# Zeros ahead of the first matmuls, two butterflies moved forward, and another division of the last norm and its stores in an eight-core transformer layer

## The chip, the cores and the metric

The kernel runs on the 8 cores of one Trainium2 chip, as one program with different inputs. Cores 0 to 3 lie on one die, 4 to 7 on the other. The time is that of the slowest core, in microseconds on the device, and the value of a kernel is the median of its runs.

## The reference

The layer is attention, a norm, a gated feed-forward block with a Walsh-Hadamard transform inside it, and a second norm. There are 2 batches of 4096 tokens with 2048 features, 16 query heads of 128 that share one key and one value head, and a hidden size of 8192. Cut to what matters:

```python
q = (x @ Wq.T + bq).reshape(B, T, 16, 128)
k, v = x @ Wk.T + bk, x @ Wv.T + bv          # one head for all 16
attn = softmax(where(s < t, q @ k.T / sqrt(128), -1e30)); attn[row 0] = 0
x = layernorm(x + (attn @ v).reshape(B, T, D) @ Wo.T + bo)
h = silu(x @ W1.T) * (x @ W3.T)
h = fwht(h)                                   # over all 8192, divided by sqrt(8192)
x = layernorm(x + h @ W2.T)
```

Both norms have no weights: `(x - mean) / sqrt(var + 1e-5)`.

## The kernel before

Each core computes 1024 tokens of one batch, as 8 tiles of 128 tokens. The program is written engine by engine: five functions, `tensor`, `vector`, `scalar`, `gpsimd` and `sync`, each list one engine's instructions in order, and semaphores alone join them. Nothing is scheduled by a planner: an instruction that waits stops all that stands behind it on its engine.

The stages, by TensorE (PE):

1. *Queries, keys, values.* `sync` loads x and the weights of heads 0 to 3 in 16 chunks, each of 128 input features (L972). PE goes chunk by chunk: in each it does two matmuls of 512 columns for each of the four heads (L401 to L404), which fill all eight PSUM banks. Head 4 (L405, `q_head`) writes the banks of head 0, so it waits until ScalarE and VectorE have copied head 0 out (`q_out`), and it waits for its weights, which `gpsimd` issues once chunk 12 has landed (L911).
2. *Attention* tile by tile, with the output projection beside it, then the first norm.
3. *The hidden layer.* 128 units of 32 matmuls. For each, ScalarE makes the silu, VectorE multiplies (L765), PE multiplies by a 128 x 128 Hadamard matrix (`h128`, L526) and ScalarE copies the result out (`hid_out`). The transform across the 64 tiles of hidden features is made of butterflies on VectorE between the units: `eight`, `four` and, last, `two` (L728), each of which is a subtract (L737) and an add (L738).
4. *Down projection.* Two halves of tokens, four quarters of the output columns: 8 passes (`ps_`) over 64 blocks (`i`) for 4 token tiles (`tt`), each a matmul of 512 columns (`down`, L549). W2 comes in 256 pairs of blocks through 16 buffers, loaded by `sync` (L1026). The first blocks of a half wait for `two`, by the semaphore `vLast`. The last blocks of each pass go tile by tile, so that the tiles end one after another: 4 of them, and 16 in the last pass.
5. *Second norm and stores.* `quarter` on VectorE adds a finished piece to the residual (L780) and takes its statistics (L782). In passes 3 and 7 `normalise` follows for each tile: VectorE aggregates (L789), ScalarE computes the reciprocal deviation by Ln and Exp (L891, L893), VectorE the bias (L792), and then both normalise 1024 of the 2048 columns (L794, L896). Tiles 0 to 3 are stored whole by `gpsimd` (L962). Of tiles 4 to 7 `gpsimd` stores the half that ScalarE made (L965) and `sync` the other (L1031). At their ends `gpsimd` and `sync` wait for their stores.

The order of the tail is what stands in this loop on VectorE and in the matching one on ScalarE:

```python
            for ps_ in range(8):
                for tt in range(4):
                    quarter(ps_, tt)
                    if ps_ == 3 or ps_ == 7:
                        normalise(4 * (ps_ // 4) + tt)
```

All matmuls are recorded at one line, L349, and the instructions that open and close the program at L48.

Of the kernel before, what the change touches and what calls it, by code (L numbers as in the profile page):

```python
# [16 lines left out]
DC = D // 128  # L17
# [7 lines left out]
def build_program():  # L25
# [22 lines left out]
    with stack:  # L48
# [38 lines left out]
        dOUT = [sem("dOUT%d" % i) for i in range(8)]  # L87
        dOUTR = [sem("dOUTR%d" % i) for i in range(4)]
# [15 lines left out]
        vV = sem("vV")  # L104
        vInit = sem("vInit")
# [15 lines left out]
        vNB2 = sem("vNB2")  # L121
# [10 lines left out]
        sRs2 = sem("sRs2")  # L132
        sNM2 = sem("sNM2")
# [207 lines left out]

        def heads(t):
            return t.rearrange("p (h x) -> p h x", h=4)


        def tensor(e):
# [202 lines left out]
            def down(ps_, i, tt):  # L549

                th, pair = ps_ // 4, 32 * ps_ + i // 2
                if ps_ % 4 == 0 and tt == 0 and i % 4 == 0:
                    e.wait_ge(vLast, 16 * th + i // 4 + 1)
                e.wait_ge(dW2[pair % NW2], 16 * (pair // NW2 + 1))
                if i == 0 and ps_ > 1:
                    e.wait_ge(vD, 4 * (ps_ - 2) + tt + 1)
                d = mm(pb[d_bank(ps_, tt)][:], vb(out_tile(i, th) + tt * 256, 128),
                       w2b[pair % NW2][:, i % 2 * 512:i % 2 * 512 + 512], i == 0, i == 63)
                if tt == 3 and i % 2 == 1:
# [19 lines left out]


        def vector(e):
            e.memset(vP3[:, :, 128:129], 1.0).then_inc(vInit, 1)
# [187 lines left out]
            def quarter(ps_, tt):  # L770

                k, dq = 4 * (ps_ // 4) + tt, ps_ % 4
                if tt < 3:
                    e.wait_ge(tDend, 3 * ps_ + tt + 1)
                else:
                    e.wait_ge(tW2, 32 * (ps_ + 1))
                if dq == 0 and tt == 0:
                    e.wait_ge(dX1R, 64 * (ps_ // 4 + 1))
                r = x1[k][:, dq * 512:dq * 512 + 512]
                e.tensor_add(r, pb[d_bank(ps_, tt)][:], r).then_inc(vD, 1)  # L780
                e.wait_ge(vD, 4 * ps_ + tt + 1)
                e.bn_stats(row_stats(k)[:, dq * 6:dq * 6 + 6], r).then_inc(vBN2, 1)  # L782

            def normalise(k):

                st = row_stats(k)
                x = x1[k][:, 1024:2048]
                e.wait_ge(vBN2, 16 * (k // 4) + 12 + k % 4 + 1)
                e.bn_aggr(st[:, 24:26], st[:, 0:24]).then_inc(vAggr2, 1)  # L789
                e.wait_ge(sRs2, k + 1)  # L790
                e.wait_ge(vAggr2, k + 1)
                e.tensor_scalar(st[:, 28:29], st[:, 24:25], st[:, 27:28], -1.0,  # L792
                                op0=ALU.mult, op1=ALU.mult).then_inc(vNB2, 1)
                e.tensor_scalar(x, x, st[:, 24:25], st[:, 27:28],  # L794
                                op0=ALU.subtract, op1=ALU.mult).then_inc(vNM2, 1)

            for i in range(16):
                two(i, 0)
# [16 lines left out]
        def scalar(e):  # L815
# [71 lines left out]
            def normalise(k):  # L887
                st = row_stats(k)
                x = x1[k][:, 0:1024]
# [235 lines left out]
```

## Time and profile before

| | us |
|---|---|
| median of 3 runs (lowest, highest) | 1932.89 (1931.35, 2036.16) |
| the profiled execution | 1913.97 |
| its span on the slowest core, core 3 | 1912.4 |
| spans of all cores | 1910.0 to 1912.4 |
| PE busy | 1880.9 |
| VectorE, ScalarE, GpSimd busy | 718.7, 489.1, 122.3 |
| mean granted clock of TensorE, share of full speed | 0.995 to 0.997 |

The profiled execution is one run by itself; its time is 1.6 us more than its span and 18.9 us less than the median. The span goes from a core's first to its last instruction. PE's busy time holds matmuls whose ends are modelled. A tail after PE's last matmul and a head before its first are in the span and not in PE's busy time.

### The profile page before, as it was taken

The numbers are of one execution on the slowest core, as the hardware profiler recorded it, in microseconds if no ns is written. First come the engines' busy times: TensorE is split into PE (matmuls) and PEld (weight loads), VectorE is DVE, ScalarE is ACT, GpSimd is POOL, SyncE is SP. The second block draws the span as 40 slices with busy tenths as digits, with TensorE's granted clock in tenths as the row PEclk, the third lists the DMA queues.
The fourth block names the chain that finished last, engine by engine and source line by source line (L and its number), as shares of the span: only waits on it lengthen the run. The fifth ranks groups of instructions, "written<-read, shape, count | busy, mean of one in ns | idle before, by whom it ended". The sixth has DMA issues, their size and how long they took to land.

```text
span 1912.4 us, 31537 instructions; the slowest of 8 cores (1910.0 to 1912.4 us)
## 1 busy us (share of the span) xinstructions
PE 1880.9 (98%) x10656; PEld 937.6 (49%) x10656; DVE 718.7 (38%) x1137; ACT 489.1 (26%) x899; POOL 122.3 (6%) x215
## 2 busy tenths in 40 slices
PE   8998999999999999999999999999999999999997
PEld 3555666666644444444444444444444444444443
DVE  1112322222132161533506767753378983021112
ACT  1113889898811111111111111111110000010001
POOL 1003462101000000000000000000000000000000
PEclk9999999999999999999999999999999999999999
DMA  9667411111155222222222222224456555596453
GB/s 283 197 183 227 136 26 24 21 21 21 21 164 211 77 77 67 79 76 68 85 69 73 82 67 78 78 84 147 149 160 221 171 154 153 153 286 192 154 151 119
DMA packets 115523, 229.77 MB, mean 120 GB/s; under 512 B 37616, under 2 KB 54016, under 8 KB 111152
## 3 DMA queue, kind: packets, MB, share of 16 engines
q1 hardware_dynamic: 108128, 180.39, 31.6%
q0 software_dynamic: 6672, 38.97, 6.0%
q10 hardware_dynamic: 576, 8.39, 1.4%
q8 instruction: 99, 1.62, 0.3%
q14 instruction: 48, 0.39, 0.1%
HBM read 203.60 MB, written 16.78 MB: 115 GB/s over the span
## 4 chain that ended last, share of the span: by engine, by line
PE 96%; ACT 1%; issue 1%; DVE 1%; DMA 1%; POOL 0%; SPq 0%; ACTq 0%; DVEq 0%; POOLq 0%
PE PS L349 96%; ACT GA L860 1%; DMA GA<-XW 1%; POOL GA L939 0%; DVE LNS L782 0%; DVE GA L780 0%; SPq L972 0%; DVE GA L621 0%; ACT GA L819 0%; ACT GA L896 0%; ACT LNS L891 0%; DVE GA L794 0%; DVE LNS L789 0%; DVE LNS L792 0%; ACT LNS L893 0%
## 5 line engine op out<-in xcount | busy, mean ns | idle before, releaser
L349 PE MATMUL PS<-GA 128*128 128x512 bf16 (+2 forms) x10496 | 1872.8, 339 | 15.7 <-DMA GA<-XW 5.1
L349 PEld LDWEIGHTS PS<-GA 128*128 128x128 bf16 x10496 | 923.4, 99 | 942.9 <-issue 39.4
L860 ACT ACTIVATE GA<-PS 128x512 bf16<-128x512 f32 (+1 forms) x576 | 302.4, 563 | 51.5 <-PE PS L349 36.2
L883 ACT ACTIVATE GA<-PS 128x512 f32<-128x512 f32 x128 | 76.5, 597 | 765.8 <-PE PS L349 765.8
L765 DVE TENSOR_TENSOR GA<-GA,PS 128x512 bf16<-128x512 f32 x128 | 88.0, 688 | 456.0 <-PE PS L349 456.0
L780 DVE TENSOR_TENSOR GA<-PS,GA 128x512 f32<-128x512 f32 x32 | 21.8, 680 | 263.5 <-PE PS L349 263.5
L635 DVE TENSOR_TENSOR GA<-PS,GA 128x512 f32<-128x512 f32 x32 | 22.1, 690 | 157.5 <-PE PS L349 155.0
L876 ACT ACTIVATE GA<-PS 128x512 bf16<-128x512 f32 x128 | 75.7, 591 | 6.9 <-PE PS L349 6.9
L939 POOL TENSOR_TENSOR GA<-GA 128x128 bf16<-128x128 bf16 x128 | 54.3, 438 | 258.3 <-ACT GA L860 256.2
L587 DVE TENSOR_SCALAR GA<-PS,BQ 128x512 bf16<-128x512 f32 x16 | 21.1, 1353 | 102.3 <-PE PS L349 102.3
L891 ACT ACT_TABLE_LOAD x1 | 1.3, 1283 | 219.1 <-DVE LNS L789 219.1
L954 POOL DMA_DIRECT2D GA<-X1D x4 | 2.1, 531 | 837.9 <-PE PS L349 837.9
L891 ACT ACTIVATE LNS<-LNS,EPSB 128x1 f32<-128x1 f32 x8 | 2.4, 294 | 207.4 <-DVE LNS L789 207.3
L349 PE MATMUL PS<-GA,CB 128*128 128x512 bf16 x128 | 48.5, 379 | 0.0
L709 DVE TENSOR_TENSOR GA<-GA 128x512 bf16<-128x512 f32 x64 | 44.3, 692 | 7.0 <-DVE GA L707 0.5
L706 DVE TENSOR_TENSOR GA<-GA 128x512 f32<-128x512 f32 x64 | 44.3, 692 | 6.7
L724 DVE TENSOR_TENSOR GA<-GA 128x512 bf16<-128x512 f32 x64 | 44.3, 692 | 6.7
L721 DVE TENSOR_TENSOR GA<-GA 128x512 f32<-128x512 bf16 x64 | 44.1, 689 | 4.1
L703 DVE TENSOR_TENSOR GA<-GA 128x512 f32<-128x512 bf16 x64 | 43.9, 686 | 0.8
L710 DVE TENSOR_TENSOR GA<-GA 128x512 bf16<-128x512 f32 x64 | 43.8, 685 | 0.0
L704 DVE TENSOR_TENSOR GA<-GA 128x512 f32<-128x512 bf16 x64 | 43.8, 685 | 0.0
L725 DVE TENSOR_TENSOR GA<-GA 128x512 bf16<-128x512 f32 x64 | 43.8, 684 | 0.0
(47 smaller groups left out, 383.7 us busy)
## 6 DMA issues: line engine op xcount, KB each, us to landing
GA<-W2S SPq DMA_DIRECT2D x256, 256.0 KB, 2.9
GA<-W1S SPq DMA_DIRECT2D x76, 512.0 KB, 3.4
GA<-W3S SPq DMA_DIRECT2D x76, 512.0 KB, 3.4
GA<-XBT SPq DMA_DIRECT2D x8, 2048.0 KB, 12.9
GA<-WOS ACTq DMA_DIRECT2D x4, 2048.0 KB, 23.4
GA<-XOWN POOLq DMA_DIRECT2D x8, 1024.0 KB, 18.4
X1D<-GA POOLq DMA_DIRECT2D x8, 1024.0 KB, 4.9
GA<-X1D POOLq DMA_DIRECT2D x8, 1024.0 KB, 14.4
```

The source lines that it names most:

```text
L349: return e.matmul(out, lhsT, rhs, start=start, stop=stop, skip_group_check=True)
L703: e.tensor_add(X[:, 0::2, :], v[:, 0::2, :], v[:, 1::2, :]).then_inc(vBf, 1)
L704: e.tensor_sub(X[:, 1::2, :], v[:, 0::2, :], v[:, 1::2, :]).then_inc(vBf, 1)
L706: e.tensor_add(Yp[:, :, 0, :], Xp[:, :, 0, :], Xp[:, :, 1, :]).then_inc(vBf, 1)
L709: e.tensor_add(v[:, 0:4, :], Y[:, 0:4, :], Y[:, 4:8, :]).then_inc(vBf, 1)
L721: e.tensor_add(X[:, 0::2, :], w[:, 0::2, :], w[:, 1::2, :]).then_inc(vBf, 1)
L724: e.tensor_add(w[:, 0:2, :], X[:, 0:2, :], X[:, 2:4, :]).then_inc(vBf, 1)
L765: e.tensor_mul(hbuf[n % 2], silu[n % 2], pb[g_bank(n) + 1][:]).then_inc(vHM, 1)
L860: e.activation(p_tile(nn)[:, c0:512], pb[score_bank(nn)][:, c0:512], AF.Exp, scale=SC).then_inc(sE, 1)
L876: e.activation(vb(hid_off(t, th), 512), pb[g_bank(n)][:], AF.Identity, scale=FW).then_inc(sHid, 1)
L883: e.activation(silu[n % 2], pb[g_bank(n)][:], AF.Silu).then_inc(sSil, 1)
L939: e.tensor_tensor(p, p, maskP, op=ALU.mult).then_inc(pMask, 1)
```

## The change

- Start: VectorE clears 1 KB per partition of the probability buffers, and PE does six matmuls of 512 columns on it into bank 0 before it waits for chunk 0. Of the 16 chunks the first 14 stay as they were; the last two are waited for together, and then each head does both.
- Hidden layer to down projection: VectorE does the first two of the sixteen `two` of the first half ahead of the product of unit 127 instead of behind it; PE does the Hadamard matmul of unit 127 behind block 7 of pass 0 instead of behind block 1.
- Last pass: 24 blocks instead of 16 go tile by tile. The last tile is computed in two halves of 256 columns in banks 7 and 2, in all 64 blocks; each half has its own add and statistics, and the aggregate of the last tile takes five groups.
- Second norm: ScalarE makes the bias from a negated mean (VectorE, during Ln and Exp) and normalises 640 columns; VectorE does the other 1408, in the last tile in two pieces of 704.
- Stores: ScalarE stores its 640 columns itself, `sync` the rest, for tiles 0 to 3 behind the load of W2 pair 176, for tiles 4 to 7 at the end, each piece by itself. `gpsimd` stores nothing. ScalarE and `sync` each wait for their stores.

```diff
 def tensor(e):
+            e.wait_ge(vWarm, 1)
+            for i in range(6):
+                mm(pb[0][:], pbuf[0][:, 0:128], pbuf[0], True, True)
-            for c in range(DC):
+            for c in range(DC - 2):
                 e.wait_ge(dXW[c], 16)
                 for h in range(4):
                     q_mm(h, c, xw3[:, c, 1024 + h * 128:1024 + h * 128 + 128])
+            e.wait_ge(dXW[DC - 2], 16)
+            e.wait_ge(dXW[DC - 1], 16)
+            for h in range(4):
+                for c in (DC - 2, DC - 1):
+                    q_mm(h, c, xw3[:, c, 1024 + h * 128:1024 + h * 128 + 128])
...
             def down(ps_, i, tt):
+                if (ps_, tt) == (7, 3):
+                    down_part(ps_, i, tt, 0, 256, pb[7][:, 0:256])
+                    down_part(ps_, i, tt, 256, 512, pb[2][:, 0:256])
+                else:
+                    down_part(ps_, i, tt, 0, 512, pb[d_bank(ps_, tt)][:])
...
-                last = 16 if ps_ == 7 else 4
+                last = 24 if ps_ == 7 else 4
...
-                    if ps_ == 0 and i == 1:
+                    if ps_ == 0 and i == 7:
                         h128(127)
-                for tt in range(4):
+                for tt in range(4 if ps_ < 7 else 3):
                     for i in range(64 - last, 64):
                         down(ps_, i, tt)
+            for i in range(64 - last, 64):
+                down_part(7, i, 3, 0, 256, pb[7][:, 0:256])
+            for i in range(64 - last, 64):
+                down_part(7, i, 3, 256, 512, pb[2][:, 0:256])
 def vector(e):
+            e.memset(vf(O_PB, 256), 0.0).then_inc(vWarm, 1)
...
+                if n == 127:
+                    two(0, 0)
+                    two(1, 0)
                 e.wait_ge(sSil, n + 1)
                 e.wait_ge(tL, n + 1)
                 e.tensor_mul(hbuf[n % 2], silu[n % 2], pb[g_bank(n) + 1][:]).then_inc(vHM, 1)
...
+                if (ps_, tt) == (7, 3):
+                    e.wait_ge(tDend, 25)
+                    add_stats(7, 3, 0, 256, pb[7][:, 0:256], 32, stats2(7, 3))
+                    e.wait_ge(tW2, 256)
+                    add_stats(7, 3, 256, 512, pb[2][:, 0:256], 33, stats2(7, 4))
...
-                e.tensor_scalar(st[:, 28:29], st[:, 24:25], st[:, 27:28], -1.0,
-                                op0=ALU.mult, op1=ALU.mult).then_inc(vNB2, 1)
+                e.tensor_scalar_mul(st[:, 28:29], st[:, 24:25], -1.0).then_inc(vNeg2, 1)
+                e.wait_ge(sRs2, k + 1)
+                for c0, c1 in pieces(k):
+                    x = x1[k][:, c0:c1]
...
 def scalar(e):
+                e.activation(st[:, 29:30], st[:, 28:29], AF.Identity,
+                             scale=st[:, 27:28]).then_inc(sNB2, 1)
...
+                e.dma_start(OUT[k][:, 0:ACOLS], x).then_inc(dOUTL, 16)
 def gpsimd(e):
-            for k in range(4):
-                e.wait_ge(sNM2, k + 1)
-                e.wait_ge(vNM2, k + 1)
-                e.dma_start(OUT[k], x1[k]).then_inc(dOUT[k], 16)
-            for k in range(4, 8):
-                e.wait_ge(sNM2, k + 1)
-                e.dma_start(OUT[k][:, 0:1024], x1[k][:, 0:1024]).then_inc(dOUT[k], 16)
-            for k in range(8):
-                e.wait_ge(dOUT[k], 16)
 def sync(e):
                 w2_load(pair)
+                if pair == 176:
+                    for k in range(4):
+                        store(k)
             for k in range(4, 8):
-                e.wait_ge(vNM2, k + 1)
-                e.dma_start(OUT[k][:, 1024:2048],
-                            x1[k][:, 1024:2048]).then_inc(dOUTR[k - 4], 16)
-            for k in range(4):
-                e.wait_ge(dOUTR[k], 16)
+                store(k)
+            e.wait_ge(dOUTR, 16 * 9)
```

VectorE at the end of the hidden layer, before: L721 to L725 are the last transform inside the units, L765 is the product of unit 127, L737 and L738 the subtract and the add of a `two`. All lie in the one large buffer GA.

```order
L724 TENSOR_TENSOR GA<-GA 128x2x256
L725 TENSOR_TENSOR GA<-GA 128x2x256
L765 TENSOR_TENSOR GA<-GA,PS 128x512
L737 TENSOR_TENSOR GA<-GA 128x1024
L738 TENSOR_TENSOR GA<-GA 128x1024
L737 TENSOR_TENSOR GA<-GA 128x1024
L738 TENSOR_TENSOR GA<-GA 128x1024
L737 TENSOR_TENSOR GA<-GA 128x1024
L738 TENSOR_TENSOR GA<-GA 128x1024
```

The same place in the changed kernel, where the product is L798, the subtract L767 and the add L768:

```order
L754 TENSOR_TENSOR GA<-GA 128x2x256
L755 TENSOR_TENSOR GA<-GA 128x2x256
L767 TENSOR_TENSOR GA<-GA 128x1024
L768 TENSOR_TENSOR GA<-GA 128x1024
L767 TENSOR_TENSOR GA<-GA 128x1024
L768 TENSOR_TENSOR GA<-GA 128x1024
L798 TENSOR_TENSOR GA<-GA,PS 128x512
L767 TENSOR_TENSOR GA<-GA 128x1024
L768 TENSOR_TENSOR GA<-GA 128x1024
```

Four instructions have moved from behind the product to ahead of it.

VectorE at the end of the program, before: the last tile's add, statistics, aggregate, bias and half of the columns, behind those of the tile before it.

```order
L794 TENSOR_SCALAR GA<-GA,LNS 128x1024
L780 TENSOR_TENSOR GA<-PS,GA 128x512
L782 BN_STATS LNS<-GA 128x6
L789 BN_AGGR LNS<-LNS 128x2
L792 TENSOR_SCALAR LNS<-LNS 128x1
L794 TENSOR_SCALAR GA<-GA,LNS 128x1024
L48 UNCONDITIONAL_BRANCH
```

The same in the changed kernel; L838 is now the negated mean.

```order
L842 TENSOR_SCALAR GA<-GA,LNS 128x1408
L807 TENSOR_TENSOR GA<-PS,GA 128x256
L809 BN_STATS LNS<-GA 128x6
L807 TENSOR_TENSOR GA<-PS,GA 128x256
L809 BN_STATS LNS<-GA 128x6
L836 BN_AGGR LNS<-LNS 128x2
L838 TENSOR_SCALAR LNS<-LNS 128x1
L842 TENSOR_SCALAR GA<-GA,LNS 128x704 x2
L48 UNCONDITIONAL_BRANCH
```

The last tile has a second, narrower pair of add and statistics, and its columns on VectorE come in two pieces.

SyncE from the last loads of W1 and W3 to the end of the program, before; W2S is W2, OUT the output.

```order
L1013 DMA GA<-W1S 128x2048
L1015 DMA GA<-W3S 128x2048
L1008 DMA GA<-W2S 128x1024 x254
L1031 DMA OUT<-GA 128x1024 x4
L48 UNCONDITIONAL_BRANCH
```

And in the changed kernel:

```order
L1057 DMA GA<-W1S 128x2048
L1059 DMA GA<-W3S 128x2048
L1052 DMA GA<-W2S 128x1024 x175
L1073 DMA OUT<-GA 128x1408 x4
L1052 DMA GA<-W2S 128x1024 x79
L1073 DMA OUT<-GA 128x1408 x3
L1073 DMA OUT<-GA 128x704 x2
L48 UNCONDITIONAL_BRANCH
```

Four stores have come into the row of W2 loads, and five stand at its end instead of four.

## Rows read from the trace of the kernel before

**Rows 1.** The page, part 1: busy us, share of the span, instructions.
```profile
PE 1880.9 (98%) x10656; PEld 937.6 (49%) x10656; DVE 718.7 (38%) x1137; ACT 489.1 (26%) x899; POOL 122.3 (6%) x215
```

**Rows 2.** Timeline of core 3, the load of x: start, length, engine, line, operation [idle before].
```profile
4.74 9.17 PE L349 MATMUL PS<-GA 128*128 128x512 bf16 x32 [4.74 <-DMA GA<-XW]
...
14.28 20.88 PE L349 MATMUL PS<-GA 128*128 128x512 bf16 x96 [0.37 <-DMA GA<-XW]
...
24.68 1.58 POOL L915 DMA_DIRECT2D GA<-WQH  x3 [19.75 <-DMA GA<-XW]
...
35.24 4.81 ACT L819 ACTIVATE GA<-PS,BQ 128x512 bf16<-128x512 f32 x4
...
36.88 8.36 PE L349 MATMUL PS<-GA 128*128 128x512 bf16 x38 [1.72 <-ACT GA L819]
```

**Rows 3.** DMA issues of core 3, 13 to 40 us: KB each, median us to landing.
```profile
GA<-WQH POOLq DMA_DIRECT2D x4, 512.0 KB, 10.8
```

**Rows 4.** Timeline of core 1, PE, the load of x.
```profile
5.62 30.61 PE L349 MATMUL PS<-GA 128*128 128x512 bf16 x128 [5.62 <-DMA GA<-XW]
```

**Rows 5.** Timeline of core 3, end of the hidden layer.
```profile
1450.60 0.69 DVE L725 TENSOR_TENSOR GA<-GA 128x512 bf16<-128x512 f32 x1
...
1452.32 0.69 DVE L765 TENSOR_TENSOR GA<-GA,PS 128x512 bf16<-128x512 f32 x1 [1.04 <-PE PS L349]
...
1453.53 0.69 DVE L738 TENSOR_TENSOR GA<-GA 128x1024 bf16<-128x1024 bf16 x1
...
1454.46 1.89 PE L349 MATMUL PS<-GA 128*128 128x512 bf16 x8 [2.25 <-DVE GA L738]
```

**Rows 6.** Stretches of core 4: length, busy by engine, granted clock, DMA share, GB/s.
```profile
1452.00:1454.00 2.00, 1.44 (x5) 0.60 (x6) 1.79 (x4) 0.00 (x0) 0.96 (x2) 0.71 1.06 386
1454.00:1456.00 2.00, 2.00 (x6) 0.72 (x5) 1.90 (x4) 0.00 (x0) 0.00 (x0) 0.50 0.86 251
```

**Rows 7.** Timeline of core 3, the tail: the last tile.
```profile
1899.26 0.68 DVE L780 TENSOR_TENSOR GA<-PS,GA 128x512 f32<-128x512 f32 x1
...
1900.85 0.26 DVE L789 BATCH_NORM_AGGREGATE LNS<-LNS 128x2 f32<-128x24 f32 x1
...
1901.59 0.20 ACT L893 ACTIVATE LNS<-LNS 128x1 f32<-128x1 f32 x1
...
1902.10 0.81 DVE L794 TENSOR_SCALAR GA<-GA,LNS 128x1024 f32<-128x1024 f32 x1
1902.28 1.24 ACT L896 ACTIVATE GA<-GA,LNS 128x1024 f32<-128x1024 f32 x1 [0.48 <-DVE LNS L792]
1904.07 0.53 POOL L965 DMA_DIRECT2D OUT<-GA  x1 [3.02 <-ACT GA L896]
```

**Rows 8.** L48 of core 3: ns min/median/max, first and last start (PEldq: PE's sequencer).
```profile
L48 PEldq DRAIN  x1: 4075/4075/4075, 1894.8 to 1894.8; - x1
...
L48 SPq DRAIN  x1: 7/7/7, 1906.9 to 1906.9; - x1
L48 POOLq DRAIN  x1: 4226/4226/4226, 1908.0 to 1908.0; - x1
```

**Rows 9.** DMA issues of core 3 from 1902.3 us on.
```profile
OUT<-GA SPq DMA_DIRECT2D x1, 512.0 KB, 3.8
```

**Rows 10.** DMA issues, core 0 from 1889 and core 7 from 1899 us.
```profile
OUT<-GA SPq DMA_DIRECT2D x1, 512.0 KB, 2.6
...
OUT<-GA SPq DMA_DIRECT2D x1, 512.0 KB, 5.4
```

**Rows 11.** Timeline of core 3, PE, 45 to 170 us: a run of 128 columns.
```profile
167.23 2.94 PE L349 MATMUL PS<-GA 128*128 128x128 bf16 x47 [0.54 <-ACT GA L824]
```

**Rows 12.** The page, part 6: DMA issues, KB each, median us to landing.
```profile
GA<-W2S SPq DMA_DIRECT2D x256, 256.0 KB, 2.9
...
OUT<-GA POOLq DMA_DIRECT2D x4, 1024.0 KB, 24.0
```

**Rows 13.** A stretch of core 3 with stores and loads together.
```profile
1680.00:1690.00 10.00, 10.00 (x47) 4.52 (x46) 6.83 (x14) 4.56 (x9) 1.62 (x4) 0.99 1.01 305
```

More of the change, by code:

```diff
@@ L86, in build_program @@
         dW2 = [sem("dW2%d" % i) for i in range(16)]
-        dOUT = [sem("dOUT%d" % i) for i in range(8)]
-        dOUTR = [sem("dOUTR%d" % i) for i in range(4)]
+        dOUTL = sem("dOUTL")
+        dOUTR = sem("dOUTR")
         tK = sem("tK")
@@ L104, in build_program @@
         vV = sem("vV")
+        vWarm = sem("vWarm")
         vInit = sem("vInit")
@@ L132, in build_program @@
         sRs2 = sem("sRs2")
+        sNB2 = sem("sNB2")
         sNM2 = sem("sNM2")
@@ L340, in d_bank, with pieces @@
             return (0, 1, 6, 7)[tt] if ps_ % 2 else 2 + tt
+        ACOLS = 640
+        def pieces(k):
+            return [(640, 2048)] if k < 7 else [(640, 1344), (1344, 2048)]
         def heads(t):
@@ L549, in down, with down_part @@
             def down(ps_, i, tt):
+                if (ps_, tt) == (7, 3):
[3 more added lines that the diff above has]
+                    down_part(ps_, i, tt, 0, 512, pb[d_bank(ps_, tt)][:])
+            def down_part(ps_, i, tt, c0, c1, out):
                 th, pair = ps_ // 4, 32 * ps_ + i // 2
@@ L555, in down @@
                 if i == 0 and ps_ > 1:
[L556 to L559, printed above, removed]
+                    e.wait_ge(vD, 4 * (ps_ - 2) + tt + 1 if c0 == 0 else 25)
+                d = mm(out, vb(out_tile(i, th) + tt * 256, 128),
+                       w2b[pair % NW2][:, i % 2 * 512 + c0:i % 2 * 512 + c1], i == 0, i == 63)
+                if c1 == 512 and tt == 3 and i % 2 == 1:
                     d.then_inc(tW2, 1)
@@ L768, in vector, with add_stats, stats2 @@
                 transform(n)
+            def add_stats(ps_, tt, c0, c1, ps, nth, into):
+                k, dq = 4 * (ps_ // 4) + tt, ps_ % 4
+                r = x1[k][:, dq * 512 + c0:dq * 512 + c1]
+                e.tensor_add(r, ps, r).then_inc(vD, 1)
+                e.wait_ge(vD, nth)
+                e.bn_stats(into, r).then_inc(vBN2, 1)
+            def stats2(k, i):
+                return row_stats(k if k < 7 else 0)[:, 6 * i:6 * i + 6]
             def quarter(ps_, tt):
-                k, dq = 4 * (ps_ // 4) + tt, ps_ % 4
@@ L773, in quarter @@
                 if tt < 3:
                     e.wait_ge(tDend, 3 * ps_ + tt + 1)
-                else:
[L776 to L782, printed above, removed]
+                elif ps_ < 7:
+                    e.wait_ge(tW2, 32 * (ps_ + 1))
@@ new lines, in quarter @@
+                if ps_ % 4 == 0 and tt == 0:
+                    e.wait_ge(dX1R, 64 * (ps_ // 4 + 1))
+                if (ps_, tt) == (7, 3):
[3 more added lines that the diff above has]
+                    add_stats(7, 3, 256, 512, pb[2][:, 0:256], 33, stats2(7, 4))
+                else:
+                    add_stats(ps_, tt, 0, 512, pb[d_bank(ps_, tt)][:], 4 * ps_ + tt + 1,
+                              stats2(4 * (ps_ // 4) + tt, ps_ % 4))
@@ L797, in vector @@
-            for i in range(16):
+                all_stats = st[:, 0:24] if k < 7 else row_stats(0)[:, 0:30]
+                e.wait_ge(vBN2, 16 * (k // 4) + 12 + k % 4 + 1 + (k == 7))
+                e.bn_aggr(st[:, 24:26], all_stats).then_inc(vAggr2, 1)
+                e.wait_ge(vAggr2, k + 1)
+                e.tensor_scalar_mul(st[:, 28:29], st[:, 24:25], -1.0).then_inc(vNeg2, 1)
+                e.wait_ge(sRs2, k + 1)
+                for c0, c1 in pieces(k):
+                    x = x1[k][:, c0:c1]
+                    e.tensor_scalar(x, x, st[:, 24:25], st[:, 27:28],
+                                    op0=ALU.subtract, op1=ALU.mult).then_inc(vNM2, 1)
@@ L798, in vector @@
+            for i in range(2, 16):
                 two(i, 0)
@@ L1025, in sync, with store @@
                 w2_load(pair)
+            def store(k):
+                for i, (c0, c1) in enumerate(pieces(k)):
+                    e.wait_ge(vNM2, k + i + 1)
+                    e.dma_start(OUT[k][:, c0:c1], x1[k][:, c0:c1]).then_inc(dOUTR, 16)
             for pair in range(NW2, 256):
```

17 lines of the change are left out of this document (7 added, 10 removed).

## The prediction

> **What bounds the kernel now.** I read the page first: PE is busy for 98% of the span [rows 1], so no change outside PE's gaps can matter, and this one leaves nearly all matmuls alone. What is left to win is 31 us: PE's idle time inside the span, the time before its first matmul and the time after its last. So I went next to the timelines of the three places that the diff touches, for what ends PE's idle time in each: the load of x, the step from the hidden layer to the down projection, and the tail.
>
> *Load of x.* On core 3, the slowest, PE starts at 4.74 us when the first chunk of x lands. 32 matmuls take 9.17 us, then 96 take 20.88 us [rows 2]. The second piece runs at 0.2175 us each; at that pace the first would take 6.96 us, so it lost 2.2 us: PE began it, out of idleness, at the pace of the 1.2 GHz level. But PE then waits 0.37 us for chunk 4, until 14.28. After the load it stands for 1.72 us until ScalarE has emptied head 0's bank.
>
> *The step to the down projection.* PE stands 2.25 us for the first add of the two-way butterfly on VectorE [rows 5]. On core 4 the granted clock reads 0.71 and then 0.50, the 1.2 GHz level, in and behind this idle time [rows 6]; on core 3 it does not fall there.
>
> *The tail.* PE's own DRAIN starts at 1894.8 and takes 4.08, so PE is done at 1898.9 [rows 8]; the span ends at 1912.4, 13.5 us later. The reader should see in the tail's rows that add, statistics, Ln, Exp and two halves of the normalisation follow each other until 1903.5, that POOL issues the last store at 1904.07 [rows 7], and that POOL's DRAIN begins at 1908.0 and takes 4.2 us while SP's takes 7 ns [rows 8]. No engine does any work in those 4.2 us.
>
> **The change part by part**, on core 3 unless said.
>
> *Zeros through TensorE.* A memset on VectorE and six matmuls that end before the first chunk lands: at the slow pace, twice 0.2175 us each, six take 2.6 us, and both engines stand idle for the 4.74 us. They can make the 1.2 GHz stretch begin and end earlier. What that is worth is set by the chunks: chunk 4 lands at 14.28 whatever PE does before it, and 96 matmuls stand behind it, so on core 3 the worth is nothing; PE only waits longer. Core 1 never waits inside its 128 matmuls [rows 4]: 30.61 us against 128 x 0.2175 = 27.84 makes 2.8 us the upper bound there. Below nothing: longer waits between chunks could let the clock fall again, some 1.6 us as on core 4 (2 x 0.29 + 2 x 0.50 in the two stretches of 2 us [rows 6]). I take 0, as core 3 is the slowest core.
>
> *Last two chunks head by head.* Head 0 now ends after the 4th of the last 16 matmuls instead of the 10th, 6 x 0.2175 = 1.3 us sooner, and ScalarE's table load, its output and PE's head 4 all move with it: 36.88 becomes 35.6. Hidden by what? Head 4's weights must have landed: POOL issues them at 24.68 and they take about 10.8 us [rows 2, 3], 35.5. That cover is thin; a tenth or two may be lost. Chunks 14 and 15 are now both waited for, but chunk 12 landed by 24.68, and PE gets to chunk 14 at 14.28 + 80 x 0.2175 = 31.7. Worth 1.3 (bounds 0 and 1.7).
>
> *Two butterflies ahead of the last product.* VectorE's last transform op starts at 1450.60 and takes 0.69, so it is free at 1451.4; the product of unit 127 held it from 1452.32 on. Now the first subtract starts at 1451.4, its add 0.6 later at 1452.0, and PE follows an add's start by 0.93 (1453.53 to 1454.46): 1452.9 instead of 1454.46 [rows 5]. Worth 1.5, bounds 0 and the whole 2.25. The product now starts behind four butterfly ops, near 1454.2, and the Hadamard matmul that needs it has moved from behind 8 to behind 32 matmuls, to about 1459.9, so 5 us cover it. SP's loads of W2 pairs 14 and 15 wait for the same product; PE needs pair 14 only 112 matmuls (24 us) in. On core 4 the fall of the clock may go too (up to 1.6 us more), which the slowest core does not share.
>
> *Tail, PE.* 64 matmuls of 512 columns become 128 of 256. No row has a run of 256. 47 of 128 columns take 2.94 us, 0.0626 each [rows 11]; a straight line to 0.2175 gives 0.114 for 256, so 64 x (2 x 0.114 - 0.2175) = 0.7 us above, nothing below; I take 0.2. Bank 2 of the new half needs VectorE's add of pass 6, done a pass boundary earlier. With 24 instead of 16 steps per tile the tiles come 5.2 us apart instead of 3.5, longer than the 3.55 us that the engines take for a tile (POOL's store: 3.02 idle and 0.53 of issue), so VectorE stops being late for the last one (it was 0.4 us late: 1899.26 against 1898.9).
>
> *Tail, behind PE's end P.* Half-width add at P+0.1. A 256-wide add or statistic costs between half a 512-wide one and a whole one (0.34 to 0.69); I take 0.45 and 0.1 for the wait, so aggregate starts at P+1.2, Exp 0.74 later (1900.85 to 1901.59) at P+1.9, and VectorE, which no longer computes the bias, starts at P+2.2. Its two pieces of 704 columns cost 0.6 each (0.80 for 1024 [rows 7]): done at P+2.9 and P+3.5. ScalarE makes the bias itself (0.3 more on its side) and does 640 columns in 0.8 instead of 1024 in 1.24: P+3.5. Each stores behind its own piece, so the last issue is at P+3.6 instead of 1904.07 = P+5.2. Landing: SP's last store of 512 KB took 3.8 [rows 9], 2.6 to 5.4 on cores 0 and 7 [rows 10]; the new ones are of 320 and 352 KB, three together, and I take 3.6. The end is P+7.2, plus 0.3 for semaphores. POOL's DRAIN now runs some 200 us earlier, behind its last load, and costs nothing there. In all P+7.5 (6.5 to 9.3) against P+13.5; with the 0.2 of PE the tail gives 5.8.
>
> The Trainium skill, in "VectorE: DVE Perf Modes", section "The DRAIN you can't avoid", says that the DRAINs of a program's frame are about 12 ns on all five engines. SP's 7 ns agrees; POOL's 4226 ns and PE's 4075 ns do not, and PE's is plainly waiting for work in flight. By the rule 4.2 us of the gain would not be POOL's to give up; by the row it is.
>
> *Stores of tiles 0 to 3.* ScalarE's 640 columns go out at once, the other 1408 (704 KB) from SP's queue behind W2 pair 176. W2 pairs 177 on stand behind four such stores. PE has 15 pairs in hand, 15 x 8 x 0.2175 = 26 us; 2.8 MB at the 305 GB/s of a stretch with DMA fully busy [rows 13] take 9.5 us and a W2 load 2.9 [rows 12]. Hidden.
>
> **Sum.** 1.3 + 1.5 + 5.8 = 8.6 us. The profiled execution took 1914.0 (span 1912.4, 1.6 around it) and becomes 1905.4. The median of the runs shown is 1932.9, 18.9 longer than the profiled one; I carry the difference over: 1924.3.
>
> **Rivals.**
> 1. *The 4.2 us stay.* If the frame waits that long behind the last store whichever engine issued it, the tail gives 1.6 and the time is 1928.5. For it: no run here ends without a POOL store. Against it: SP waited for its own stores too, and its DRAIN took 7 ns. By the rule of the Trainium skill above the time would come out this way.
> 2. *The warm-up pays.* If the chunks come as on core 1, the slowest core too gains 1.5 to 2.5 at the load, and with the clock kept up at the down projection a little more: 1921.5. Against it: cores 3 and 4 wait for chunk 4.
> 3. *W2 starves behind SP's stores.* In SP's queue the four stores stand in front of W2 pair 177. POOL's four large stores took 24.0 us to land [rows 12]. If SP's took that long one after another, pair 177 would land 96 + 2.9 us after its issue; PE has 26, so it stands 73 us and the time is 1997, slower than before. The point from which it decides: with a landing of over 26 + 8.6 = 35 us the gain is gone. Against it: the 305 GB/s.
>
> **How the numbers follow.** Forecast 0.63, rival 1 0.15, rival 2 0.16, rival 3 0.02, the rest for nothing named. The likeliest time is 1924.3. From its bounds the gain is 4.5 to 11; rivals 1 and 2 lie within, and two of the three runs shown differ by 1.5: range 1918.5 to 1930. 2% is 39 us, about what a measurement of this kernel can tell from no change; no case but rival 3 reaches it: faster 0.02, same 0.96, slower 0.02.
>
> **What would show it.** Right: PE's wait on ScalarE's line behind the load shrinks from 1.72 to about 0.4; the wait on the butterfly from 2.25 to 0.7; POOL's DRAIN stands some 200 us before the end; the end lies 7 to 8 us behind PE's last matmul, on a store from SP or ScalarE. Wrong: a DRAIN of some 4 us as the last thing on another engine; PE waiting for W2 behind pair 176; the clock at 0.50 during the load of x; the last stores landing later than 5 us after their issue.

## The result, and the profile after

The changed kernel takes 1922.28 us (median of five runs, 1920.29 to 1923.95). Against the kernel before that is a ratio of 0.9949, with a 95% interval of 0.9927 to 0.997: 0.5% faster. The interval holds no ratio of 1, so the change is clear of the noise, and it is less than 2%. In microseconds it is 9.8 from the mean of the kernel before's two lowest runs, 1931.35 and 1932.89. The forecast was 1924.3 and 8.6 us. Runs in which a die was disturbed by a lower clock are left out of the times here and below, which are medians of the rest, and of the profile of e5 only the four cores of the other die are read.

The page of the profiled run, part 1, slowest core, answers to [rows 1]:

```profile
PE 1899.7 (99%) x10726; PEld 950.4 (49%) x10726; DVE 721.8 (38%) x1141; ACT 489.9 (26%) x907; POOL 118.1 (6%) x207
```

PE is busy 18.8 us longer, though of its 70 additional matmuls 64 only make halves of others and six are the zeros. The list of cores of the same run (span, mean granted clock) says why:

```profile
core 0: 1920.8 us, clock 0.986
...
core 4: 1903.3 us, clock 0.997
...
die 0 (median of its cores): 1918.7 us, clock 0.986
die 1 (median of its cores): 1903.2 us, clock 0.997
```

Cores 0 to 3 ran 15.5 us longer than the others, at a lower clock. That is no stage of the kernel: it comes in stretches, most of them of some 5 us, and but for one near 200 us the other die has none at the same time. Two stretches of core 0 (length, busy by engine, granted clock, DMA share, GB/s):

```profile
610.00:615.00 5.00, 5.00 (x25) 2.28 (x24) 0.02 (x1) 1.08 (x2) 0.53 (x1) 1.00 0.74 299
615.00:620.00 5.00, 5.00 (x22) 2.13 (x21) 1.92 (x2) 0.87 (x2) 0.53 (x1) 0.86 0.32 131
```

In the second, PE is just as busy and does 22 matmuls instead of 25. The records of this run hold 22 pieces at a granted clock of 0.81 on each of cores 0 to 3, 125 us in all, and one (15 us) on each of cores 4 to 7. So the places that the change touches are read on core 4, whose one piece lies in none of them.

*Load of x*, core 4, PE and then ScalarE; it answers to [rows 2]:

```profile
1.60 2.72 PE L357 MATMUL PS<-GA 128*128 128x512 bf16 x6 [1.60 <-DVE GA L611]
5.21 30.18 PE L357 MATMUL PS<-GA 128*128 128x512 bf16 x126 [0.89 <-DMA GA<-XW]
35.91 2.32 PE L357 MATMUL PS<-GA 128*128 128x512 bf16 x10 [0.52 <-ACT GA L867]
```

```profile
32.88 1.28 ACT L867 ACT_TABLE_LOAD   x1 [32.88 <-PE PS L357]
```

The zeros end at 4.3 us, PE is idle for 0.89 us until chunk 0, and the wait ahead of head 4 is 0.52 us where it was 1.72.

*The step to the down projection*, core 4, VectorE and PE; it answers to [rows 5]. L798 is the product of unit 127, `PS<-GA,CB` the Hadamard matmul that needs it:

```profile
1449.51 0.68 DVE L755 TENSOR_TENSOR GA<-GA 128x512 bf16<-128x512 f32 x1
1450.29 0.69 DVE L767 TENSOR_TENSOR GA<-GA 128x1024 bf16<-128x1024 bf16 x1
1450.90 0.69 DVE L768 TENSOR_TENSOR GA<-GA 128x1024 bf16<-128x1024 bf16 x1
...
1452.90 0.68 DVE L798 TENSOR_TENSOR GA<-GA,PS 128x512 bf16<-128x512 f32 x1
```

```profile
1451.84 7.07 PE L357 MATMUL PS<-GA 128*128 128x512 bf16 x32 [0.72 <-DVE GA L768]
1458.74 0.38 PE L357 MATMUL PS<-GA,CB 128*128 128x512 bf16 x1
```

The wait is 0.72 us instead of 2.25. The product, now behind four butterfly operations, begins at 1452.90, and nobody waits for it: its matmul starts 5.8 us later.

*The tail*, core 4; it answers to [rows 7] and [rows 8]. First the timeline of the last tile, then the DRAIN with which each engine closes the program (ns, first and last start), then the DMA issues from 1880 us on:

```profile
1894.51 0.42 DVE L807 TENSOR_TENSOR GA<-PS,GA 128x256 f32<-128x256 f32 x1 [0.72 <-PE PS L357]
1895.04 0.43 DVE L809 BATCH_NORM_STATS2 LNS<-GA 128x6 f32<-128x256 f32 x1
1895.57 0.29 DVE L836 BATCH_NORM_AGGREGATE LNS<-LNS 128x2 f32<-128x30 f32 x1
...
1896.65 1.21 DVE L842 TENSOR_SCALAR GA<-GA,LNS 128x704 f32<-128x704 f32 x2 [0.53 <-ACT LNS L941]
...
1897.08 0.92 ACT L947 ACTIVATE GA<-GA,LNS 128x640 f32<-128x640 f32 x1
1898.07 0.34 ACTq L950 DMA_DIRECT2D OUT<-GA  x1
```

```profile
L48 POOLq DRAIN  x1: 26615/26615/26615, 1675.0 to 1675.0; - x1
L48 PEldq DRAIN  x1: 1333/1333/1333, 1893.1 to 1893.1; - x1
...
L48 SPq DRAIN  x1: 7/7/7, 1902.0 to 1902.0; - x1
L48 ACTq DRAIN  x1: 8/8/8, 1903.0 to 1903.0; - x1
```

```profile
OUT<-GA ACTq DMA_DIRECT2D x4, 320.0 KB, 4.8
OUT<-GA SPq DMA_DIRECT2D x2, 352.0 KB, 3.5
```

PE is done at 1893.1 + 1.33 = 1894.4. ScalarE issues the last store at 1898.07, it lands at about 1903.0, and the span ends at 1903.3, 8.9 us behind PE, where it was 13.5 on core 3 before. POOL's DRAIN begins at 1675.0 and is over 200 us before anybody needs POOL.

### The profile page after: what moved, and what is told of

Same layout as the page of the kernel before. It is cut to its first block, busy times and chain, and to the rows that moved or that the text cites. A ratio compares the mean times of both kernels' runs of the same rounds, so it can differ in the third digit from the quotient of the medians.

```text
span 1920.8 us, 31761 instructions; the slowest of 8 cores (1902.7 to 1920.8 us)
## 1 busy us (share of the span) xinstructions
PE 1899.7 (99%) x10726; PEld 950.4 (49%) x10726; DVE 721.8 (38%) x1141; ACT 489.9 (26%) x907; POOL 118.1 (6%) x207
## 4 chain that ended last, share of the span: by engine, by line
PE 97%; ACT 1%; issue 1%; DVE 1%; DMA 1%; POOL 0%; SPq 0%; ACTq 0%; DVEq 0%; POOLq 0%
PE PS L357 97%; ACT GA L908 1%; DMA GA<-XW 1%; POOL GA L993 0%; DVE GA L651 0%; DVE GA L751 0%; DVE GA L755 0%; SPq L1016 0%; DVE GA L752 0%; ACT GA L947 0%; DVE GA L754 0%; ACT GA L872 0%; DVE GA L767 0%; DVE GA L665 0%; ACT LNS L894 0%
## 5 line engine op out<-in xcount | busy, mean ns | idle before, releaser
L357 PEld LDWEIGHTS PS<-GA 128*128 128x128 bf16 x10566 | 936.1, 99 | 944.6 <-issue 76.0
L798 DVE TENSOR_TENSOR GA<-GA,PS 128x512 bf16<-128x512 f32 x128 | 88.1, 688 | 456.0 <-PE PS L357 456.0
L807 DVE TENSOR_TENSOR GA<-PS,GA 128x512 f32<-128x512 f32 (+1 forms) x33 | 21.9, 665 | 265.8 <-PE PS L357 265.8
L665 DVE TENSOR_TENSOR GA<-PS,GA 128x512 f32<-128x512 f32 x32 | 22.1, 691 | 162.8 <-PE PS L357 162.5
```

What stands on the lines that cost most here:

```text
L357: return e.matmul(out, lhsT, rhs, start=start, stop=stop, skip_group_check=True)
L798: e.tensor_mul(hbuf[n % 2], silu[n % 2], pb[g_bank(n) + 1][:]).then_inc(vHM, 1)
```

## The experiments

All times are beside runs of the kernel before on the same chip: 1913.0 us for e1 to e4, 1913.0 for e5 to e8, 1913.3 for e9 to e11. "Falls" are cores on which the granted clock drops to 0.50 at the step to the down projection; P is the end of PE's own DRAIN. The columns behind the ratio are read from the profiled run, as means over its eight cores (four for e5).

| run | us | ratio, 95% interval | head 4 starts | wait at its front, by starts of matmuls | the same at the step | falls | from P to the end |
|---|---|---|---|---|---|---|---|
| before again (e1) | 1913.7 | 1.0001, 0.999 to 1.0013 | 36.7 | 2.10 | 2.63 | 3 of 8 | 14.3 |
| change again (e8) | 1903.2 | 0.9944, 0.9924 to 0.9963 | 35.2 | 0.87 | 1.10 | 0 | 7.9 |
| change, third (e10) | 1903.1 | 0.9948, 0.9934 to 0.9962 | 35.4 | 0.83 | 1.10 | 0 | 7.9 |
| stores only (e2) | 1909.1 | 0.9982, 0.997 to 0.9994 | 36.7 | 2.10 | 2.63 | 6 of 8 | 10.2 |
| GpSimd ends last (e4) | 1906.1 | 0.9964, 0.995 to 0.9977 | 35.5 | 0.85 | 1.10 | 0 | 11.5 |
| one bank, 16 (e7) | 1903.5 | 0.9946, 0.9926 to 0.9965 | 35.3 | 0.87 | 1.10 | 0 | 9.3 |
| chunks to the last (e5) | 1904.9 | 0.9953, 0.9936 to 0.997 | 36.3 | 2.10 | 1.10 | 0 of 4 | 7.9 |
| butterflies behind (e6) | 1906.2 | 0.9963, 0.9945 to 0.9981 | 35.4 | 0.84 | 2.63 | 5 of 8 | 7.9 |
| no zeros (e3) | 1902.7 | 0.9948, 0.993 to 0.9965 | 35.9 | 0.81 | 1.10 | 0 | 8.2 |
| no zeros again (e11) | 1902.2 | 0.9942, 0.9929 to 0.9955 | 35.3 | 0.81 | 1.10 | 0 | 7.6 |
| table and butterfly early (e9) | 1901.2 | 0.9936, 0.9923 to 0.9949 | about 35 | at most 0.43 | none | 0 | 7.9 |

**Both kernels again.** Is the lower clock of cores 0 to 3 something that the change brings? e1 is the kernel before, e8 and e10 are the changed kernel, with no edit.

> The kernel before, unchanged, profiled and timed once more. In the trace of the changed kernel cores 0 to 3 end 15 to 18 us after cores 4 to 7 (granted clock 0.986 against 0.997); in the one profile of the kernel before both dies ended together at 0.995 to 0.997. Theory A (the lower clock of cores 0 to 3 comes to both kernels, and the profile of before was a run without it): most runs here show cores 0 to 3 near 0.986 and 1927 to 1932 us, cores 4 to 7 near 0.997 and 1910 to 1912 us. Theory B (the change brings the lower clock about): all eight cores near 0.996 and 1910 to 1914 us. The time is that of before, ratio 1.00 by both.

> The changed kernel, unchanged, on the chip that also runs the next three. Theory A (the lower clock of cores 0 to 3 in its first profile, 0.986, belongs to that chip or hour and not to the change): all eight cores at 0.997 to 0.999, spans 1900 to 1903, time about 1902.5, ratio to before 0.994 to 0.995. Rival (the change brings it): cores 0 to 3 again at 0.986 and 15 us behind.

> The changed kernel once more, beside the two others of this call: 1902 to 1904 us, cores at 1898 to 1902.

The kernel before ran 1913.7 with spans of 1908.2 to 1911.3, at clocks of 0.996 to 0.997. Taken alone this is what Theory B of e1 had, by which the change brings the lower clock; the run that decides is the changed kernel on another chip (e8):

```profile
die 0 (median of its cores): 1900.2 us, clock 0.999
die 1 (median of its cores): 1899.1 us, clock 0.999
```

Neither has a single stretch at 0.81 in its records, on any core. The profile of the kernel before that the prediction was made from has three or four on each of cores 0 to 3 (19 to 23 us in all) and none on cores 4 to 7, so the pattern was there without the change. The change does not bring it. How many the timed runs of 1931.35 and 1932.89 had is in no record; that the 18.9 us between the first profile and its median are these stretches is argued, not shown. There the change gains 9.8 to 10.2 us of 1913.

**The stores alone.** e2 is the kernel before with GpSimd's stores taken over by the other two queues, halves and last pass as they were:

```diff
 def gpsimd(e):
-            for k in range(4): ...
-            for k in range(4, 8): ...
-            for k in range(8):
-                e.wait_ge(dOUT[k], 16)
 def scalar(e):
+                e.wait_ge(sNM2, k + 1)
+                e.dma_start(OUT[k][:, 0:1024], x).then_inc(dOUT[k], 16)
 def sync(e):
+                if pair == 176:
+                    for k in range(4):
+                        store(k)
```

> The kernel before, with one part of the change: ScalarE stores its halves, SyncE the others (tiles 0 to 3 behind W2 pair 176), GpSimd stores nothing. Theory A (GpSimd's DRAIN at the end, 4.2 us, was paid because GpSimd had issued the last store and waited for it): the end moves from 13.3 us behind PE's last matmul to about 8.8, cores 4 to 7 end near 1907, ratio about 0.998. Rival (the frame waits for the last store whoever issues it): a DRAIN of some 4 us stands last on SyncE or ScalarE, cores 4 to 7 stay at 1910 to 1911.

3.9 us came off the time and 4.1 off the stretch behind P. The DRAINs of core 3 (ns, start), against [rows 8]:

```profile
L48 POOLq DRAIN  x1: 28952/28952/28952, 1675.9 to 1675.9; - x1
...
L48 SPq DRAIN  x1: 7/7/7, 1904.7 to 1904.7; - x1
L48 ACTq DRAIN  x1: 8/8/8, 1906.2 to 1906.2; - x1
```

The engine that now waits for the last store, ScalarE, drains in 8 ns (GpSimd's DRAIN stands at 1675.9, over 200 us before the end). The rival by which about 4 us stay whichever engine issued the store is out.

**GpSimd last, with nothing of its own.** In e4 the changed kernel's GpSimd waits at its end for the stores that the others issued:

```diff
 def gpsimd(e):
+            e.wait_ge(dOUTL, 16 * 8)
+            e.wait_ge(dOUTR, 16 * 9)
```

> The changed kernel, with GpSimd waiting at its end for the stores of ScalarE and SyncE; it still issues none. So GpSimd's DRAIN comes last again, with its own DMAs landed some 200 us before. Theory A (the DRAIN has a fixed length of its own, 4.2 us, whatever is in flight): it is 4.2 us again and the end moves from 8.8 to about 13 us behind PE, ratio to the changed kernel 1.002. Rival (the DRAIN waits for what GpSimd's own queue has lately moved; in the changed kernel it took 24 to 27 us behind the loads of the residual): it takes some ns and the end stays at 8.8.

The end of core 3:

```profile
L48 ACTq DRAIN  x1: 8/8/8, 1899.8 to 1899.8; - x1
L48 POOLq DRAIN  x1: 3572/3572/3572, 1899.8 to 1899.8; - x1
```

All stores have landed, GpSimd's own loads some 200 us before, and its DRAIN still takes 3.57 us, on all eight cores. So Theory A is right in kind and 0.65 us too long; what the difference to the 4.23 of the kernel before is made of is not shown. From P to the end it is 11.5 instead of 7.9 to 8.2, and the time is 3.4 us over that of e3 on the same chip.

**The last pass.** e7 is the changed kernel with `last = 16`, and the last tile in one bank of 512 columns with one add and one statistic.

```diff
-                if (ps_, tt) == (7, 3):
-                    down_part(ps_, i, tt, 0, 256, pb[7][:, 0:256])
-                    down_part(ps_, i, tt, 256, 512, pb[2][:, 0:256])
...
-                last = 24 if ps_ == 7 else 4
+                last = 16 if ps_ == 7 else 4
```

> The changed kernel with the last pass as before: 16 blocks tile by tile instead of 24, the last tile in one bank with one add and one statistic of 512 columns. The new shares of the norm and the stores stay. Theory A (VectorE and ScalarE keep up with 3.5 us per tile or nearly so, and the last add and statistic cost 0.26 more each): the end comes 0.5 to 1.5 us later behind PE, PE itself 0.2 sooner, so 0.3 to 1.3 us slower. Rival (the stores of the tiles crowd each other at 3.5 us per tile, landing 2 us later): 2 to 3 us slower.

The time is 0.4 us longer, inside its interval; the trace tells more. Behind P 9.3 us instead of 7.9, in front of it 0.16 less (442.45 instead of 442.61 from PE's start at the step to P, on all eight cores of e7 and e8): the last pass gives 1.4 and costs 0.16. Core 3 of e7, PE's own DRAIN and the last aggregate:

```profile
L48 PEldq DRAIN  x1: 4075/4075/4075, 1886.4 to 1886.4; - x1
```

```profile
1892.45 0.26 DVE L824 BATCH_NORM_AGGREGATE LNS<-LNS 128x2 f32<-128x24 f32 x1
```

PE is done at 1890.5 and the aggregate starts 2.0 us later; in the rows of core 4 above it starts at P + 1.1.

**Chunk by chunk to the last.** e5 undoes the head-by-head order.

```diff
-            for c in range(DC - 2):
+            for c in range(DC):
...
-            for h in range(4):
-                for c in (DC - 2, DC - 1):
-                    q_mm(h, c, xw3[:, c, 1024 + h * 128:1024 + h * 128 + 128])
```

> The changed kernel with all 16 chunks of x taken chunk by chunk, as before (the zeros stay). Theory A (1.3 us): PE's idle time ahead of head 4 is 2.1 between matmul starts instead of 0.8 to 0.9 on every core, and the kernel is 1.2 us slower than the changed one. Rival (head 4's weights land late anyway and hide it): head 4 starts within 0.4 us of where it did.

On core 0 the wait of [rows 2] is back to the hundredth:

```profile
36.98 3.40 PE L357 MATMUL PS<-GA 128*128 128x512 bf16 x15 [1.72 <-ACT GA L862]
```

By starts of matmuls the wait is 2.10 against 0.87, 1.2 us, on all four cores, and the time 1.7 us longer. The half us more than the wait is of the size by which runs of one kernel differ (1902.2 to 1903.9 in e8).

**Butterflies behind.** e6 puts the two `two` behind the product again and the Hadamard matmul to block 1.

```diff
-                if n == 127:
-                    two(0, 0)
-                    two(1, 0)
...
-                    if ps_ == 0 and i == 7:
+                    if ps_ == 0 and i == 1:
```

> The changed kernel with the two butterflies and the Hadamard matmul put back where they were. Theory A: the gap between matmul starts at the end of the hidden layer is 2.63 instead of 1.10 us on every core, and about half of the cores show a granted clock of 0.50 for 3.4 us behind it, which costs these 1.7 more; the kernel is 1.5 to 3.2 us slower than the changed one. Rival (only the gap counts, the falls of the clock come at random): as many such falls with the change as without.

It costs 3.0 us (the runs, 1905.5 to 1906.5, lie apart from the 1902.2 to 1903.9 of e8), twice the 1.5 of the wait. The rest is the clock. Stretches of core 4 in e6, with the columns of [rows 6]:

```profile
1450.00:1452.00 2.00, 1.63 (x7) 0.85 (x8) 1.79 (x4) 0.00 (x0) 0.76 (x2) 0.86 1.01 271
1452.00:1454.00 2.00, 2.00 (x6) 0.61 (x5) 1.90 (x4) 0.54 (x1) 0.00 (x0) 0.50 1.00 346
1454.00:1456.00 2.00, 2.00 (x9) 0.84 (x8) 1.79 (x4) 0.05 (x1) 0.00 (x0) 0.79 1.02 321
```

and of core 4 in the changed kernel (e8):

```profile
1448.00:1450.00 2.00, 1.28 (x7) 0.48 (x5) 1.85 (x3) 0.00 (x0) 0.58 (x2) 1.00 0.00 0
1450.00:1452.00 2.00, 2.00 (x11) 0.91 (x10) 2.00 (x5) 0.00 (x0) 1.52 (x3) 1.00 0.15 39
1452.00:1454.00 2.00, 2.00 (x11) 0.94 (x10) 1.83 (x3) 0.00 (x0) 0.00 (x0) 1.00 1.12 371
```

PE goes down to the 1.2 GHz level behind the long idle time, 6 matmuls in 2 us instead of 11, and loses 2 x (0.14 + 0.50 + 0.21) = 1.7 us. The way from the step to P shows the same loss: 444.2 to 444.3 us on the five cores of e6 that fell and 442.61 on the three that did not. Of the cores in profiles with the long wait 17 of 32 fell (before 3, e1 3, e2 6, e6 5); of those with the short one (the profiled run, e3 to e5, e7, e8, e10, e11) 0 of 60. In e6 the five fallen cores are the five slowest, and in e1 and e2 the two slowest are among the fallen; in the profile that the prediction was made from the slowest is not.

**No zeros.** e3 and e11 leave out the wait for the memset and the six matmuls, which feed nothing.

```diff
-            e.wait_ge(vWarm, 1)
-            for i in range(6):
-                mm(pb[0][:], pbuf[0][:, 0:128], pbuf[0], True, True)
```

> The changed kernel without the six matmuls on zeros (the memset stays). Theory A (the zeros are worth nothing where a chunk of x comes late, and at most 1 to 2 us on a core whose chunks come early): over the eight cores the start of head 4 moves by 0 to 1.5 us, mean about 0.5; the end of the slowest core does not move by more than 1. Rival (the zeros pay on every core): head 4 starts 1.5 to 2.5 us later on all eight.

> The changed kernel without the six matmuls on zeros, a second time. In the first look head 4 started at 35.9 us in the mean of eight cores (latest 37.5), with the zeros at 35.2 to 35.5 (latest 35.9 to 36.6). Theory A (what the zeros give is set by the chunks, 0.5 us in the mean, and the time cannot show it): mean 35.6 to 36.3, latest core 36.5 to 38, time within 1 us of the changed kernel. Rival (they give nothing at all, the first look was the luck of the chunks): mean 35.0 to 35.5.

1902.7 and 1902.2 us without them, 1903.2 and 1903.1 with them: nothing gained. The start of head 4 says little more. In e3 it is 35.9 us in the mean, half a microsecond later than with the zeros, as Theory A had it; in e11 it is 35.3, latest 36.0, and that is the rival of e11, by which the half microsecond was the luck of the chunks.

The zeros do shorten the slow stretch. With them (the profiled run, e4, e6, e7, e8 and e10) 4 to 8 matmuls on a mean core start over 0.3 us apart before PE reaches its full pace, without them (e1, e3, e11) 11. Where the chunks take this back can be seen on two cores of e8. Core 5:

```profile
4.55 2.06 PE L357 MATMUL PS<-GA 128*128 128x512 bf16 x8 [0.22 <-DMA GA<-XW]
6.87 1.89 PE L357 MATMUL PS<-GA 128*128 128x512 bf16 x8 [0.26 <-DMA GA<-XW]
9.26 1.89 PE L357 MATMUL PS<-GA 128*128 128x512 bf16 x8 [0.51 <-DMA GA<-XW]
11.65 22.61 PE L357 MATMUL PS<-GA 128*128 128x512 bf16 x104 [0.51 <-DMA GA<-XW]
34.71 3.61 PE L357 MATMUL PS<-GA 128*128 128x512 bf16 x16 [0.45 <-ACT GA L867]
```

and core 2:

```profile
4.61 29.57 PE L357 MATMUL PS<-GA 128*128 128x512 bf16 x126 [0.28 <-DMA GA<-XW]
34.62 3.40 PE L357 MATMUL PS<-GA 128*128 128x512 bf16 x15 [0.44 <-ACT GA L867]
```

Core 5 is at full pace nearly from its first chunk (8 in 2.06 and then in 1.89 us) and then waits 1.3 us for chunks 1 to 3. Core 2 runs its first eight or so at half the pace and waits for none; it reaches head 4 at 34.62, core 5 at 34.71.

**A step further.** e9 puts one butterfly ahead of the last transform (at unit 126), has ScalarE load its table before the first output, and lets GpSimd issue the weights of the heads from 4 on two chunks sooner.

```diff
+                if n == 126:
+                    two(0, 0)
                 transform(n)
                 if n == 127:
-                    two(0, 0)
                     two(1, 0)
...
+            e.activation(LNS[:, 255:256], BQ[:, 0:1], AF.Identity)
...
-            e.wait_ge(dXW[12], 16)
+            e.wait_ge(dXW[10], 16)
```

> The changed kernel, with three more moves: a one-column activation at ScalarE's start, so that the table load no longer stands between head 0 and head 4; GpSimd asks for the weights of head 4 behind chunk 10 instead of 12; the first butterfly moves one unit further forward (it needs only the first two of the eight four-way steps), the second stays ahead of the last product. Theory A (both gaps that are left are these waits): the gap ahead of head 4 falls from 0.8 to about 0.25 and the one at the end of the hidden layer from 1.10 to about 0.25, together 1.4 us; ratio to the changed kernel 0.9993. Rival (something else is late next, the weights of head 4 or the second butterfly): one of the gaps stays over 0.6.

It is faster than the kernel before and the changed kernel, by 1.9 us against the latter beside it (1901.2 and 1903.1; the intervals of the two ratios overlap, the runs, 1900.2 to 1902.2 and 1903.1 to 1904.1, do not). On all eight cores no wait of PE is on record at either place. On core 0 ScalarE's outputs start with no table load ahead of them, and PE runs on:

```profile
29.68 8.58 PE L357 MATMUL PS<-GA 128*128 128x512 bf16 x39
...
31.88 4.83 ACT L868 ACTIVATE GA<-PS,BQ 128x512 bf16<-128x512 f32 x4 [21.95 <-PE PS L357]
```

The table load of 1.28 us could give no more than the 0.4 to 0.5 that PE still waited there, the butterfly the 0.72: 1.2 together, or 1.5 by starts of matmuls. Where the rest of the 1.9 comes from is open, and the three moves were not run one by one.

## Why the prediction was right, and where it was wrong

Two steps failed. The sum put the fall of the clock behind the butterfly's wait at nothing, where it costs 1.7 us; and the chances took 2% for what a measurement can tell, where the interval is 0.2% to either side. Both are worked out below, each in its place.

*What bounds the kernel*: right. What moved are PE's gaps and the time around its matmuls, at the three places named, and the clock behind one of the gaps.

*Zeros, taken as 0*: right in the time, and core 5 of e8 shows the reason given, that the chunks set the worth. It is not the whole of it: in e11, without zeros, seven of eight cores wait for no chunk behind the first, run 11 slow matmuls and still come to head 4 at 35.3. What the zeros save, 3 to 7 slow matmuls that cost some 0.2 us more each, less the waits for chunks, can't be told from what the landing of the chunks changes from run to run (35.3 and 35.9 without them). The rival by which they pay 1.5 to 2.5 us is out by e3 and e11. The clock did not fall again between the chunks: the short waits of core 5 above stand between runs at full pace.

*Head by head, 1.3*: right; 1.2 by e5. The cover by the weights is as thin as said. On one core of e8 the weights come last:

```profile
34.61 5.77 PE L357 MATMUL PS<-GA 128*128 128x512 bf16 x26 [0.64 <-DMA GA<-WQH]
```

which is the "tenth or two" (0.64 against 0.43 to 0.53 on others).

*Butterflies, 1.5*: the wait is right (2.63 to 1.10, so 1.53), and PE follows the add by 0.94 as it did by 0.93. The step that failed is the sentence behind it: "On core 4 the fall of the clock may go too (up to 1.6 us more), which the slowest core does not share". I had one execution, in which core 3 was the slowest and did not fall there. Which cores fall changes from run to run, in three of the four profiles with the long wait the slowest core is one of them, and the time is the slowest core's; so the 1.7 us belonged into the sum nearly whole. This is the largest part of the missing gain: e6 gives 3.0 for the edit that I priced at 1.5.

*Tail, 5.8*: 6.4 by the mean of the cores (14.3 to 7.9) less 0.16 for PE, 6.3 in all; P + 7.5 was forecast and 7.5 to 9.0 measured in e8. It came out a little higher because core 3 of the profile, with 13.5, is below the 14.3 of e1. The shares: the stores taken off GpSimd 4.1 (e2), the last pass 1.4 (e7), and what is left for the new division of the norm and of its stores 0.9 (10.2 in e2 to 9.3 in e7); this last share is a difference of two runs and was not tried by itself. A 256-wide add took 0.42 (I took 0.45), PE's split 0.16 (0.2), the last issue came at P + 3.6 as forecast; the last landing took 4.9 instead of 3.6 on core 4. There two stores from SyncE are on their way beside ScalarE's 320 KB; that they slow it is not shown.

*The rival that 4.2 us stay*: out, by e2 and by the 8 ns. The rule of the Trainium skill from which it came, in "VectorE: DVE Perf Modes", section "The DRAIN you can't avoid" (about 12 ns on every engine), agrees with SyncE's 7 and ScalarE's 8 ns and not with GpSimd's 3572 ns behind nothing at all. The row was right to go by; that GpSimd's DRAIN is long with nothing in flight, the prediction did not say.

*The rival that W2 starves*: out. SyncE's four stores landed in 11.8 us (median), far from the 35 at which they would have cost something, and no wait of PE is on record from 1640 us on. The issues of core 4, 1640 to 1800 us:

```profile
GA<-W2S SPq DMA_DIRECT2D x93, 256.0 KB, 3.2
...
OUT<-GA SPq DMA_DIRECT2D x4, 704.0 KB, 11.8
```

*The sum.* By the means of e1 and e8: load 1.5, step 1.5, falls 0.6 (three of eight cores), tail 6.3, together 9.9 on the mean core, whose span went from 1909.9 to 1899.6, by 10.3. On the slowest core the falls count 1.7, together 11.0, against 10.0 (1911.3 to 1901.3): the slowest core of e8 has a fall at another place, of which more below. The forecast of 8.6 lacked the falls; the load gave 0.2 more than forecast and the tail 0.5.

*The range*: the bounds of the parts add up to 3.5 to 11.0 us, not 4.5 to 11, and the lower end, 1918.5, lies 1.9 us below what 11 us and the 1.5 of scatter give. Neither slip changes the outcome.

*From the profile to the median*: "I carry the difference over" held here to 2 us, but I carried 18.9 us without knowing what they were, and that they came again was luck. On two other chips the kernel before takes 1913 us, and on one of them the changed kernel takes 1903: the difference is not there. The gain was the forecast; the absolute time depended on the chip.

*The chances*: "2% is 39 us, about what a measurement of this kernel can tell from no change". This failed. I read the resolution off three runs shown, of which one is 5% over the others. The interval measured is 0.2% to either side (0.9927 to 0.997, clear of 1), the runs of the kernel before that are counted beside the experiments lie within 0.1% of their median, and the 8.6 us that I forecast myself are 0.45%. By this, "same 0.96" was the wrong account of my own sum: what I had worked out was a kernel that is faster by twice what can be told apart.

## What to carry to other kernels

Let no engine with a slow end be the last one: move the final stores and their wait to queues whose engines drain in nanoseconds, and look at the DRAIN rows at the program's end before anything else in a tail. A gap on PE costs its length and, where the clock falls behind it, more: here 1.7 us for each fall. As the time is the slowest core's and the fall hits other cores in each run, price it as if the slowest core had it. State the size that a measurement can resolve from repeated runs, and don't expect a gain from speeding up work that a transfer holds back anyway.

## What the runs showed of the hardware that was not expected

- GpSimd's closing DRAIN takes 3572 ns with nothing in flight (e4), 4226 behind its own store [rows 8], and 23 to 29 us where it starts while its loads are landing (26615 and 28952 above). SyncE's and ScalarE's take 7 and 8 where the engine has waited for its stores; ScalarE's takes 1252 on core 3 of the kernel before, where it starts with the last normalisation still running (1902.3 against [rows 7]).
- The granted clock dropped to 0.50 behind a gap of 2.6 us between matmuls on 17 of 32 cores and behind one of at most 1.1 us on none of 60. What decides between cores with the same gap is open. The slowest core of e8, core 1, is the only one of that run with another such fall, at 187.6 us in the attention, behind a wait of 1.88 us that core 6 has too (1.87) without a fall. The change does not touch this place, and core 3 of the first profile, the slowest there, has such a fall at 189.9.
- At the start the column of the granted clock does not show the slow pace. Core 3 of e8, with the columns of [rows 6]:

```profile
6.00:8.00 2.00, 2.00 (x6) 0.76 (x5) 0.00 (x0) 0.00 (x0) 0.00 (x0) 1.00 0.86 199
8.00:10.00 2.00, 2.00 (x7) 0.77 (x6) 0.00 (x0) 0.00 (x0) 0.00 (x0) 1.00 1.00 262
10.00:12.00 2.00, 2.00 (x11) 0.91 (x10) 0.00 (x0) 0.00 (x0) 0.00 (x0) 1.00 1.00 308
```

  Six or seven matmuls in 2 us against 11, all at a printed 1.00. There the count is the clock to read, and the number at which PE speeds up differs from core to core in the same run (0 to 13 slow matmuls behind the same zeros).
- On one chip the granted clock went to 0.81 in some 22 stretches on one die and one on the other, in the same program that had none on another chip. What sets them off was not tried.
